# Splitting the first weight load, a shorter group norm, a new order with more filler, and a last tile finished in halves

## What was changed

The load of the first weights (97 rows) becomes a load of 96 rows and one of the last row; the other loads follow as before, none waiting. Group norm takes the difference from the group's mean in one matmul with a matrix "identity minus group mean", forms the spread in one operation of VectorE that reads PSUM, and for images 0 and 1 reads the transposed x from PSUM with no copy; image 1 has its own PSUM bank and its transposes stand ahead of image 0's projections. Filler counts and the order on every engine are new. The last expert of the last tile is done in two column halves, each with its own PSUM bank, mixing, addition, transposes and store. The diff, cut; the rest of the order lists is reordering of the same calls, and filler counts.

```diff
-        xT = each("xT", NB, [C, N])
+        xT = each("xT", NB - 2, [C, N])
         gn_stats = each("gn_stats", NB, [C, 6])
         gn_mv = each("gn_mv", NB, [C, 2])
         gn_mean = each("gn_mean", NB, [C, 1])
-        gn_dif = each("gn_dif", NB, [C, 1])
-        gn_sq = each("gn_sq", NB, [C, 1])
...
-        xT_ps = ps[0:C, FRONT, 0:N]
-        gmean_ps, gvar_ps = ps[0:C, FRONT, 0:1], ps[0:C, FRONT, 1:2]
+        def x_bank(b):
+            return OUT_B if b == 1 else FRONT
+
+        xT_ps = [ps[0:C, x_bank(b), 0:N] for b in range(NB)]
+        gdif_ps = [ps[0:C, x_bank(b), N:N + 1] for b in range(NB)]
+        gvar_ps = [ps[0:C, x_bank(b) if b else TAIL_B, N + 1:N + 2] for b in range(NB)]
...
+        last_final_ps = [ps[:, bank, 0:NP * C].rearrange("p (q c) -> p q c", q=NP) for bank in (TAIL_B, FRONT)]
+        last_down_ps = [ps[0:C, bank, 0:N] for bank in (P_BANKS + 1, OUT_B)]
...
             load(x_in[:, 0, :, :], x[:, 0, :, :], x_loaded[0])
-            load(w_in[:, :], w_first, first_loaded)
+            load(w_in[0:C, :], w_first[0:C, :], first_loaded)
+            load(w_in[C:C + 1, :], w_first[C:C + 1, :], first_loaded)
             load(x_in[:, 1:NB, :, :], x[:, 1:NB, :, :], x_loaded[1])
             load(params[:, :], w_params, params_loaded)
...
-            for t in range(NT):
-                sp.wait_ge(out_ready, t + 1)
-                sp.dma_start(out[:, t * FP:(t + 1) * FP, :], out_sb[t][:, :, :]).then_inc(out_stored, 16)
-            sp.wait_ge(out_stored, 16 * NT)
+            sp.wait_ge(out_ready, 1)
+            sp.dma_start(out[:, 0:FP, :], out_sb[0][:, :, :]).then_inc(out_stored, 16)
+            for h in range(2):
+                sp.wait_ge(last_out, h + 1)
+                sp.dma_start(out[:, FP + h * NP:FP + (h + 1) * NP, :], out_sb[1][:, h * NP:(h + 1) * NP, :])\
+                    .then_inc(out_stored, 16)
+            sp.wait_ge(out_stored, 16 * 3)
...
             clear_values(0)
-            clear_maxima(0)
+            clear_values(1)
             consts_late()
-            clear_maxima(1)
-            clear_values(1)
             gn_rstd_of(0)
             gn_rstd_of(1)
+            clear_maxima(1)
+            gn_rstd_of(2)
+            round_weights(2, 0)
             round_weights(1, 0)
-            gn_rstd_of(2)
+            round_weights(1, 1)
...
                 pe.wait_ge(x_loaded[min(b, 1)], 16)
                 if b == 0:
                     pe.wait_ge(pool_const, 6)
-                elif b <= 2:
+                elif b == 2:
                     pe.wait_ge(q_copied, b)
-                else:
+                elif b == 3:
                     pe.wait_ge(v_copied, b)
                 for p in range(NP):
-                    last = pe.transpose(xT_ps[:, p * TP:(p + 1) * TP], x_in[:, b, p, :], ident[:, :])
+                    last = pe.transpose(xT_ps[b][:, p * TP:(p + 1) * TP], x_in[:, b, p, :], ident[:, :])
                 last.then_inc(xT_ready, 1)
 
-            def gmean(b):
+            def gdif(b):
                 pe.wait_ge(gn_stats_ready, b + 1)
-                pe.matmul(gmean_ps, group_mean[:, :], gn_mv[b][:, 0:1], start=True, stop=True).then_inc(gmean_ready, 1)
+                if b == 0:
+                    pe.wait_ge(group_dif_ready, 1)
+                pe.matmul(gdif_ps[b], group_dif[:, :], gn_mv[b][:, 0:1], start=True, stop=True).then_inc(gdif_ready, 1)
 
             def gvar(b):
                 pe.wait_ge(spread_ready, b + 1)
-                pe.matmul(gvar_ps, group_mean[:, :], gn_spread[b][:, :], start=True, stop=True).then_inc(gvar_ready, 1)
+                if b:
+                    pe.wait_ge(gn_mean_ready, b + 1)
+                pe.matmul(gvar_ps[b], group_mean[:, :], gn_spread[b][:, :], start=True, stop=True).then_inc(gvar_ready, 1)
 
             def q_proj(b):
                 pe.wait_ge(xh_ready, b + 1)
-                pe.wait_ge(first_loaded, 16)
+                pe.wait_ge(first_loaded, 32)
                 pe.wait_ge(ones_set, b + 1)
                 if b == 0:
                     pe.wait_ge(pads_set, 4)
                     pe.wait_ge(weights_spread, 1)
+                elif b == 1:
+                    pe.wait_ge(q_copied, 1)
...
+            def down_halves(c):
+
+                done = NC + (NE - 1) * CH + c
+                pe.wait_ge(hidden_ready, done + 1)
+                if c == 0:
+                    pe.wait_ge(mixed, NE + NE - 2)
+                w = down_w[:, NE - 1, c * C:(c + 1) * C]
+                for h in range(2):
+                    last = pe.matmul(last_down_ps[h], w, hidden[done % HB][:, h * N:(h + 1) * N], start=c == 0,
+                                     stop=c == CH - 1)
+                    if c == CH - 1:
+                        last.then_inc(last_down, 1)
+
+            def final_half(h):
+                pe.wait_ge(last_added, h + 1)
+                if h == 0:
+                    pe.wait_ge(out_ready, 1)
+                for p in range(NP):
+                    q = NP * h + p
+                    last = pe.transpose(last_final_ps[h][:, p, :], y_acc[1][:, q * TP:(q + 1) * TP], ident[0:C, 0:C])
+                last.then_inc(last_final, 1)
...
-            busy_until_shifted(0,  7)
+            busy_until_shifted(0,  15)
             x_transpose(0)
-            busy_until_shifted(0,  5)
-            gmean(0)
-            busy_until_shifted(0,  4)
+            busy_until_shifted(0,  8)
+            gdif(0)
             gvar(0)
+            busy_until_shifted(0,  9)
+            x_transpose(1)
+            busy_until_shifted(0,  3)
             k_proj(0)
+            gdif(1)
             q_proj(0)
-            v_proj(0)
-            x_transpose(1)
-            scores_of(0, 0)
-            busy_until_shifted(0,  4)
-            gmean(1)
-            max_transpose(0, 0)
             busy_until_shifted(0,  2)
             gvar(1)
+            scores_of(0, 0)
+            v_proj(0)
+            k_proj(1)
+            q_proj(1)
+            max_transpose(0, 0)
+            scores_of(0, 1)
+            x_transpose(2)
             shifted_scores(0, 0)
-            scores_of(0, 1)
-            q_proj(1)
-            k_proj(1)
-            x_transpose(2)
+            v_proj(1)
+            scores_of(1, 0)
+            gdif(2)
             max_transpose(0, 1)
+            gvar(2)
+            shifted_scores(0, 1)
             pv(0, 0)
-            scores_of(1, 0)
-            gmean(2)
-            shifted_scores(0, 1)
-            v_proj(1)
-            gvar(2)
+            q_proj(2)
...
-            down(1, 9)
-            down(1, 10)
-            down(1, 11)
-            final(1)
+            down_halves(0)
+            down_halves(1)
+            down_halves(2)
+            final_half(0)
+            final_half(1)
...
+            def x_of(b):
+                return xT_ps[b] if b < 2 else xT[b - 2][:, :]
+
             def gn_stats_of(b):
-                dve.wait_ge(xT_copied, b + 1)
-                dve.bn_stats(gn_stats[b][:, :], xT[b][:, :]).then_inc(gn_stat_step, 1)
+                if b < 2:
+                    dve.wait_ge(xT_ready, b + 1)
+                else:
+                    dve.wait_ge(xT_copied, b - 1)
+                dve.bn_stats(gn_stats[b][:, :], x_of(b)).then_inc(gn_stat_step, 1)
                 dve.wait_ge(gn_stat_step, b + 1)
                 dve.bn_aggr(gn_mv[b][:, :], gn_stats[b][:, :]).then_inc(gn_stats_ready, 1)
 
             def gn_spread_of(b):
 
-                dve.wait_ge(gmean_ready, b + 1)
-                dve.tensor_copy(gn_mean[b][:, :], gmean_ps).then_inc(gn_mean_ready, 1)
-                dve.wait_ge(gn_mean_ready, b + 1)
-                dve.tensor_tensor(gn_dif[b][:, :], gn_mv[b][:, 0:1], gn_mean[b][:, :], ALU.subtract)\
-                    .then_inc(gn_dif_ready, 1)
-                dve.wait_ge(gn_dif_ready, b + 1)
-                dve.tensor_tensor(gn_sq[b][:, :], gn_dif[b][:, :], gn_dif[b][:, :], ALU.mult).then_inc(gn_sq_ready, 1)
-                dve.wait_ge(gn_sq_ready, b + 1)
-                dve.tensor_tensor(gn_spread[b][:, :], gn_sq[b][:, :], gn_mv[b][:, 1:2], ALU.add)\
-                    .then_inc(spread_ready, 1)
+                dve.wait_ge(gdif_ready, b + 1)
+                dve.scalar_tensor_tensor(gn_spread[b][:, :], gdif_ps[b], gdif_ps[b], gn_mv[b][:, 1:2],
+                                         ALU.mult, ALU.add).then_inc(spread_ready, 1)
+                dve.tensor_tensor(gn_mean[b][:, :], gn_mv[b][:, 0:1], gdif_ps[b], ALU.subtract)\
+                    .then_inc(gn_mean_ready, 1)
+
+            def group_deviation():
+                dve.wait_ge(pool_const, 6)
+                dve.tensor_tensor(group_dif[:, :], ident[0:C, 0:C], group_mean[:, :], ALU.subtract)\
+                    .then_inc(group_dif_ready, 1)
 
             def gn_var_of(b):
                 dve.wait_ge(gvar_ready, b + 1)
-                dve.tensor_scalar(gn_var[b][:, :], gvar_ps, GN_EPS, None, ALU.add).then_inc(gn_var_ready, 1)
```

(236 more changed lines are left out.)

76 lines of the change are left out of this document (34 added, 42 removed).

## The program it belongs to

```python
def reference(x, ...weights...):
    def _gn(v, G=32, eps=1e-05):        # group norm: mean and variance over H, W and the 3 channels of a group
        g = v.reshape(B_, H_, W_, G, C_ // G)
        m = jnp.mean(g, axis=(1, 2, 4), keepdims=True)
        s = jnp.var(g, axis=(1, 2, 4), keepdims=True)
        return ((g - m) / jnp.sqrt(s + eps)).reshape(v.shape)
    # x is 32 x 16 x 16 x 96, f32
    # L0: softmax attention in 8 x 8 windows, 12 heads of 8: w_qkv, b_qkv, w_proj, b_proj
    x = x + _L0_conv_ref(_gn(x), L0_conv_w_qkv, L0_conv_b_qkv, L0_conv_w_proj, L0_conv_b_proj)
    t = _to_tokens(x)
    # L1 attention: linear attention, feature map of k and v, masked 8 x 8 products per head, projection
    t = t + _L1_attn_ref(_ln_t(t), ...)
    # L1 ffn: 4 experts 96 -> 384 -> 96 with exact gelu, softmax gate, top 2 of 4, renormalised shares
    t = t + _L1_ffn_ref(_ln_t(t), ...)
    return _from_tokens(t, x)
```

## The kernel as it stood

| | |
|---|---|
| time before, median of 3 | 118.36 us (118.36 to 120.05) |
| profiled execution: time, span of its slowest core | 120.15 us, 117.2 us |
| spans of the eight cores | 113.9 to 117.2 us |
| TensorE busy | 102.0 us (87%) |
| VectorE busy | 70.8 us (60%) |
| ScalarE, GpSimd busy | 44.0 us (38%), 27.2 us (23%) |

### One profiled run, no edit

How to read it: one execution, slowest core, us unless ns; L and a number is a source line. 1 busy time by engine, 2 the same in 40 slices (tenths; PEclk the granted TensorE clock), 3 DMA queues, 4 the chain that set the end, 5 groups by cost and what they waited for, 6 DMA issues and landing times.

```text
span 117.2 us, 2749 instructions; the slowest of 8 cores (113.9 to 117.2 us)
## 1 busy us (share of the span) xinstructions
PE 102.0 (87%) x1079; PEld 64.1 (55%) x1079; DVE 70.8 (60%) x234; ACT 44.0 (38%) x91; POOL 27.2 (23%) x59
## 2 busy tenths in 40 slices
PE   5713999999899998998998787999999999999940
PEld 3503546576776877675877454565464545554310
DVE  3640676698987689975686795315636755026441
ACT  4101402213264634643362116963429426246000
POOL 6910003001020233935268222002207100000000
PEclk9985555799999999999999999999999999999999
DMA  1899600000000000000000000360000000800101
GB/s 34 135 339 310 234 27 17 0 0 8 0 6 0 6 0 6 0 0 6 3 6 0 3 0 6 95 179 0 0 0 0 0 0 14 257 0 0 67 0 67
DMA packets 1694, 5.33 MB, mean 46 GB/s; under 512 B 209, under 2 KB 850, under 8 KB 1490
## 3 DMA queue, kind: packets, MB, share of 16 engines
q1 hardware_dynamic: 1682, 5.17, 15.3%
HBM read 4.76 MB, written 0.41 MB: 44 GB/s over the span
## 4 chain that ended last, share of the span: by engine, by line
PE 73%; DMA 8%; DVE 6%; ACT 5%; issue 4%; POOL 2%; SPq 0%; DVEq 0%; POOLq 0%
PE ps L765 18%; DMA w_in<-w_first 8%; PE ps L593 6%; PE ps L613 6%; PE ps L628 6%; PE ps L753 5%; PE ps L754 4%; PE ps L533 2%; PE ps L521 2%; PE ps L663 2%; PE ps L555 2%; PE ps L678 2%; PE ps L744 2%; PE ps L547 2%; PE ps L693 2%
## 5 line engine op out<-in xcount | busy, mean ns | idle before, releaser
L765 PE MATMUL ps<-hidden,stage 128*96 128x512 f32 x48 | 22.7, 592 | 0.0
L1046 ACT ACTIVATE hidden<-ps,params 128x512 f32<-128x512 f32 x24 | 15.4, 691 | 12.1 <-PE ps L754 12.1
L753 PE MATMUL ps<-in_a,up_a 128*128 128x512 f32 x24 | 12.9, 540 | 0.0
L988 ACT ACTIVATE probs<-ps 128x768 f32<-128x768 f32 x8 | 6.5, 811 | 15.2 <-PE ps L613 15.2
L555 PE MATMUL ps<-filler 128*128 128x256 bf16 x58 | 10.8, 317 | 1.1 <-DVE filler L1168 1.1
L765 PEld LDWEIGHTS ps<-hidden,stage 128*96 128x96 f32 x48 | 7.6, 163 | 7.0 <-issue 5.1
L1236 DVE TENSOR_TENSOR k_heads<-ps,head_rows_of 128x768 f32<-128x768 f32 x8 | 7.4, 949 | 4.4 <-PE ps L533 4.3
L754 PE MATMUL ps<-in_b,up_b 128*128 128x512 f32 x24 | 9.5, 395 | 0.0
L1247 DVE TENSOR_REDUCE neg_max<-ps 128x12 f32<-128x768 f32 x8 | 7.6, 955 | 2.2 <-PE ps L593 2.2
L1431 DVE SCALAR_TENSOR_TENSOR y_scaled<-ps,params,mix_rows 96x512 f32<-96x512 f32 x6 | 4.5, 747 | 6.3 <-PE ps L765 6.2
L593 PE MATMUL ps<-k_heads,q_sb 64*64 64x384 f32 x64 | 8.2, 589 | 0.0
(11 more groups left out here) (158 smaller groups left out, 177.9 us busy)
## 6 DMA issues: line engine op xcount, KB each, us to landing
mix_rows<-mix_dram SPq DMA_DIRECT2D x2, 768.0 KB, 5.9
stage<-w_a SPq DMA_DIRECT2D x1, 768.0 KB, 12.5
stage<-w_b SPq DMA_DIRECT2D x1, 768.0 KB, 14.0
stage<-w_down SPq DMA_DIRECT2D x1, 576.0 KB, 14.7
out<-out_sb SPq DMA_DIRECT2D x2, 192.0 KB, 1.9
params<-w_params SPq DMA_DIRECT2D x1, 316.0 KB, 10.1
x_in<-x SPq DMA_DIRECT2D x1, 288.0 KB, 9.3
stage<-w_c SPq DMA_DIRECT2D x1, 192.0 KB, 14.0
```

The source lines that it names most:

```text
L753: pe.matmul(up_bank(t, n), up_a[:, e, cols], in_a[t][:, :], start=False, stop=False)
L765: pe.matmul(down_ps[e % 2], down_w[:, e, cols], hidden[done % HB][:, :], start=c == 0, stop=c == CH - 1).then_inc(down_done, 1)
L988: act.activation(probs[g % 2][:, :, :].rearrange("p (b h) t -> p b (h t)", b=2), pT_ps, ACT.Exp, scale=SCALE).then_inc(probs_ready, 1)
L1046: act.activation(hidden[done % HB][:, :], up_bank(t, n), ACT.Gelu, bias=up_bias[:, n:n + 1])\
```

## Timing with the edit

New time over old: 0.950, so faster.

The changed kernel took 113.09 us (median of 4 runs, 113.01 to 113.22). The kernel before took 118.97 us beside it (118.36 to 120.05). The ratio is 0.950, with a 95% interval of 0.939 to 0.960. Some executions of either kernel have one die at a lower clock and take longer; medians are over all executions, ratios over those without it.

What follows compares the result with a forecast made beforehand. The prediction took one load, the first weights, to bound the kernel up to 10.6 us, then TensorE's half clock to 20 us. Terms 2.2 + 2.6 + 0.7 = 5.5 us, from 118.36 to 112.9 us, range 109.8 to 116.0.

Steps and rivals of the forecast that it cites:

- The load: Start: the 97-row form makes the load slow; split, weights land at about 4 us, other images at 5 to 6.
- The first term: Start, up to the first K projection: it begins at about 8.3 us against 10.64, 2.2 us saved.
- The second term: From 10 to 20 us: denser filler ends TensorE's half clock before the projections; 2.6 us saved, with VectorE then bounding.
- What is gained is kept: After 23 us: TensorE is nearly full, so the time gained earlier is kept.
- the new order counted as zero: After 23 us: the rest of the new order was counted as zero gain.
- The tail: End, after the last expert: halves overlap the serial VectorE steps, transposes and addition, and the last store halves; 0.7 us.
- The rival: Start: images still land at 11 us behind expert loads, second image's transposes stall TensorE; about 119 us; slower given 0.04.

Runs made afterwards that it cites:

- thin filler: The changed kernel with the filler ahead of the first K projection at the counts of the kernel before (7, 5, 4 and none instead of 15, 8, 9 and 3): 117.93 us.

## Looking back

### Why the prediction was right, and where its terms were off

**The main cause.** 4.6 of the 5.9 us come from two things at the start: the first weights and the images behind them land early, and filler (matmuls on a zero tile, in pieces) keeps TensorE busy for most of the time from 1.4 us on, so that it enters the projections at 2.4 GHz instead of 1.2 GHz. In the kernel before, the split load alone gave 117.36 us, filler alone 116.56 us, both 114.37 us; 118.97 us was the start and 113.09 us the end. There the two nearly add up. In the changed kernel each is needed for nearly all of the gain: taking away 19 of the 35 early pieces cost 4.8 us (117.93 us), and loading the 97 rows whole again made it 120.25 us, no better than the kernel before. The remaining 1.3 us go with the new order, the shorter group norm and the halved tail; the tail is worth 0.7 us of it.

**The load: right.** The prediction held that the 97-row form made the load slow and that the images behind it only queued after it. With 96 rows and one row the weights were there at 5.2 us instead of 10.16, and the images landed 4.9 us after issue instead of 9.3, with the same large loads behind them. So loads that follow without a wait did no harm here. The Trainium skill, "DMA: Bandwidth & Descriptors", section "Why a DMA increments its semaphore by 16 and not by 1", says that a load runs on the largest number of DMA engines, up to 16, that divides the outer dimension of both its source and its destination. By that rule 97 rows, a prime number, use one engine and 96 rows use sixteen; the two landing times agree with it.

**The first term, 2.2 us for the earlier K projection: too large.** It started at 9.40 us, not at 8.3, which is 1.24 us saved (the prediction's own two starts, 10.64 and 8.3, are 2.3 us apart). The prediction did not walk down the other engines' lists. Fifteen pieces of filler at the low pace put the first transposes at 4.57 us instead of 2.96. Then VectorE still had memsets to do until 6.02 us, among them some of later images, which the new order had moved ahead of the statistics; it began the statistics 0.84 us after the transposes ended. In the kernel before, with a copy of x in between, that gap was 0.93 us. From the start of the statistics to the normalised image it took 3.30 us, 3.46 us before: three small operations gone from the chain, but a new matrix (0.22 us) made in between and a slower normalisation out of PSUM (0.54 against 0.41 us). So from the end of the transposes to the normalised image it took 4.14 us instead of 4.39: the rebuilt group norm saved 0.25 us, not the 0.9 us of the copy and the three operations that were struck out. The kernel before with split load and filler, and the old group norm, started the projection at 8.91 us on its slowest core, half a microsecond ahead of the changed kernel, and at 8.05 us on four others.

**The second term, 2.6 us for the clock: right in kind, too small.** From the K projection to the first sum with x after the attention (the residual) the kernel before took 21.44 us on its slowest core and the changed one 15.73 us, 5.7 us less. (On three of the eight cores of the kernel before the low pace ended sooner and the stretch took 19.6 to 19.7 us; the slowest core sets the time.) In the old order the clock alone is worth 3.9 us of this (21.60 us at low pace with the load split, 17.74 us with filler too), in the new one 4.5 us (20.27 against 15.73). The prediction had 4 to 5 us that the matmuls could shrink, and took off about half for masks and maxima on VectorE; 3.9 us came through. That these wait for the matmuls in turn would explain it, but was only argued. The other 2.0 us (17.74 to 15.73) are the new order's.

**"What is gained is kept", and the new order counted as zero: wrong in its parts, near the truth in its sum.** From the residual to the last exponential of the window attention every kernel in the old order took 25.1 us (25.10 before, 25.11 with split, filler or both), whatever its lead. In the new order it takes 27.1 us (27.12, and 27.13 with thin filler). So the 2.0 us that the new order gains ahead of the residual it gives back just behind it. From there to the first expert matmul it gains 2.0 us once more (13.1 against 15.1 us) on five cores, and 0.7 us (14.4 us) on the three where the clock dips at about 60 us; the expert matmuls then take 0.6 us longer. Which of its exchanges does each was not isolated. The net is small: the best cores span 110.8 us in the kernel before with split load and filler and 110.0 us in the changed one, of which the tail is 0.8 us; on the slowest it is 111.7 against 111.3 us. The two times are 1.3 us apart, and the part that these spans do not show stays open. Load and clock are passed on in full: with both added to the kernel before, 5.4 us at the residual, 5.4 us at the first expert matmul, 5.5 us of span.

**The tail, 0.7 us: right.** 5.1 us from last matmul to the end became 4.3 us, and with the old tail put back every core without a dip of the clock was 0.6 to 0.9 us longer.

The account on the slowest cores, 117.2 to 111.3 us: K projection earlier, -1.2; K projection to residual, -5.7; residual to last exponential, +2.0; on to the first expert matmul, -0.7; experts, +0.6; tail, -0.8; sum -5.9 (rounded terms -5.8). The prediction summed 5.5 us from three terms; an overestimate of 1.0 us in the first and an underestimate of 1.3 us in the second (3.9 for 2.6) cancelled most of each other, and the new order's gains and losses, which it counted as zero, came to little. Load and clock as causes were foreseen; that the sum came so near is in good part luck.

**The rival.** The strongest way to a slower kernel was that the second image's transposes, now ahead of the projections, would wait for images landing at 11 us. With the split they do not. With the load whole they did: the wait was 2.64 us on the slowest core, the low clock came back, and the kernel took 120.25 us. The mechanism was real, and the split load disarmed it. The late landing came from the 97-row load in front of the images, though, and not from the expert loads behind them, which the rival blamed: with the split the images land at 7.1 us with those loads queued as before.

**What the middle still costs.** The changed kernel's cores end at 110.0 or at 111.3 us, and the 1.3 us between them come from one stretch. Core 5, then core 0, from 60 us on:

```profile
60.85 3.44 PE L573 MATMUL ps<-filler 128*128 128x256 bf16 x16
...
60.73 1.91 PE L573 MATMUL ps<-filler 128*128 128x256 bf16 x16
```

Sixteen pieces of filler run at the low pace on core 5 (granted clock 0.66 of full speed in 60 to 65 us) and at the high one on core 0 (1.00), though both run the same list and stood within 0.02 us of each other at 60.2 us. They stand in TensorE's order ahead of a transpose whose input was ready, at 62.9 us on core 5, so a low clock turns filler into delay (by how much fewer pieces would shorten it was not tried): ScalarE's copy behind that transpose starts at 64.55 us on core 5 and at 63.23 us on core 0. The slowest core sets the time, so the change is held back by this 1.3 us.

### What to carry to other kernels

Look at a load's outer dimension before its size: one odd row can make 109 KB take 8.9 us and hold up what is queued behind it. When such a wait is removed, check in the trace at which pace TensorE leaves it, by the duration of identical matmuls; here removing the wait gave 1.6 us, and keeping the engine busy as well gave 4.6 us. Before counting operations struck out of a chain as gain, find what the engine has in its list ahead of the chain, and measure the chain from its first operation to its last.

### What the runs showed of the hardware that was not expected

- In the kernel before with only the load split, TensorE ran at the low pace up to about 19.7 us on the slowest core (scores 1.56 us, 0.88 us later) although the profile has it busy for 10.0 of the 10 us from 10 to 20 us; with 24 pieces of filler put ahead, in the kernel with the load whole, it was at the high pace by 11.36 us. What kept the clock low was not separated.
- A wait for the images of 2.64 us cost the high clock on one core, and the later start and the low pace behind it put that core 6.15 us behind at the residual. In the same execution waits of 1.26, 1.82 and 2.04 us cost it too, while cores that waited 1.25, 1.26, 1.80 and 1.89 us came back at the high pace: neighbouring lengths of wait gave both outcomes. The Trainium skill, "TensorE: Matmul & The Clock Gate", section "HAM oscillation — how this bites in real kernels", describes longer waits for data, from which TensorE starts again at the low clock; the slow core agrees in kind, after the shorter wait of 2.64 us.
- The row of the granted clock can read full speed (1.00, also in 10 to 20 us) while identical matmuls take 1.56 instead of 0.88 us: it did so through the whole span of the kernel with only the load split. The slowest core of the kernel before, with the same durations, reads 0.5 there. The first of these cores had not reached the high pace before (four pieces of filler in 1.01 us), the second had (0.60 us) and lost it.
